# Rows of edges outside a visit's block left out of the gather, by an index past the table

**Profiler page.** One profiled execution on the slowest core, in us unless ns is written; L12 is line 12 of the kernel. 1 busy time (PEld: TensorE's weight loads), 2 busy tenths in 40 slices (PEclk: granted clock), 3 DMA queues, 4 the chain that ended last, 5 costly groups with the idle time before them and its releaser, 6 DMA issues. The chain is left out here.

```text
span 2206.2 us, 53834 instructions
## 1 busy us (share of the span) xinstructions
PE 1904.7 (86%) x14846; PEld 1297.9 (59%) x14847; DVE 1500.3 (68%) x4361; ACT 1133.9 (51%) x2499; POOL 871.1 (39%) x1357
## 2 busy tenths in 40 slices
PE   6999967555899999999997688846999999999997
PEld 4666645553588887888786455533455454445553
DVE  7988858887777777777776999966444443453333
ACT  4444521110578887788786666635343443443332
POOL 1020019990366666666663111102333333332332
PEclk9999987557999999999999899977999999999999
DMA  7454534410599999999997777754655655655541
GB/s 277 129 148 144 181 106 168 171 78 1 175 360 359 344 363 358 342 357 361 347 356 283 205 223 222 222 204 165 242 208 186 245 191 201 232 167 168 176 157 68
DMA packets 136017, 490.18 MB, mean 222 GB/s; under 512 B 17250, under 2 KB 17458, under 8 KB 133760
## 3 DMA queue, kind: packets, MB, share of 16 engines
q0 software_dynamic: 99168, 347.42, 46.1%
q1 hardware_dynamic: 36768, 141.71, 17.9%
HBM read 419.17 MB, written 81.17 MB: 227 GB/s over the span
## 5 line engine op out<-in xcount | busy, mean ns | idle before, releaser
L1117 PE MATMUL main_ps<-rows,O 128*128 128x256 f16 x4992 | 574.3, 273 | 47.9 <-DVE acc L1053 29.5
L1100 ACT ACTIVATE O<-O,pk 128x128 f16<-128x128 f16 x1664 | 499.9, 387 | 121.1 <-DVE O L1070 118.9
L1117 PEld LDWEIGHTS main_ps<-rows,O 128*128 128x128 f16 x4992 | 464.1, 98 | 115.2 <-DVE acc L1053 34.6
L1039 POOL DMA_INDIRECT rows<-projected,idx x416 | 395.4, 950 | 194.8 <-issue 85.0
L1074 DVE TENSOR_SCALAR O<-O,pk 128x128 f16<-128x128 f16 x1664 | 319.7, 267 | 14.8
L1802 PE MATMUL x_h<-w_p,gram 128*128 x1344 | 303.8, 383 | 18.0 <-ACT gram L1755 8.7
L1817 PE MATMUL x_o<-w_p,gram 128*128 x1344 | 308.0, 379 | 1.4 <-ACT gram L1771 1.4
L1851 PE MATMUL pj_ps<-gram,xsT 128*125 128x512 f16 x1200 | 270.4, 385 | 8.1 <-ACT xsT L400 4.1
L1802 PEld LDWEIGHTS x_h<-w_p,gram 128*128 128x128 f16 x1344 | 130.9, 99 | 168.4 <-issue 26.7
L1851 PEld LDWEIGHTS pj_ps<-gram,xsT 128*125 128x125 f16 x1200 | 163.7, 139 | 102.6 <-DVE gram L594 5.7
L1817 PEld LDWEIGHTS x_o<-w_p,gram 128*128 128x128 f16 x1344 | 129.2, 98 | 147.1 <-issue 1.6
(11 more groups left out here) (348 smaller groups left out, 2595.2 us busy)
## 6 DMA issues: line engine op xcount, KB each, us to landing
w_f<-in_L_ffn_W_dram SPq DMA_DIRECT2D x14, 2048.0 KB, 13.7
b_t<-in_L_ffn_b_dram SPq DMA_DIRECT2D x56, 512.0 KB, 3.7
projected_f<-xp_f POOLq DMA_DIRECT2D x25, 500.0 KB, 3.7
projected<-xp POOLq DMA_DIRECT2D x25, 500.0 KB, 4.6
out_dram<-n_x POOLq DMA_DIRECT2D x25, 500.0 KB, 8.0
x_after_gnn_normed<-PK POOLq DMA_DIRECT2D x25, 500.0 KB, 4.5
xt<-in_x_dram SPq DMA_DIRECT2D x24, 512.0 KB, 3.3
n_own<-projected_f SPq DMA_DIRECT2D x24, 512.0 KB, 6.5
```

The source lines that it names most:

```text
L1039: pool.indirect_dma_start(out=rows[:, 4 * p + k, :, :].rearrange("k n d -> k (n d)"), out_offset=None, in_=xp_d[:, :], in_offset=bass.Indi ...
L1100: ins = act.activation(O[:, k, 1 + HEADS + h, :], O[:, k, 0, :], ACT.Copy, scale=pk[:, p, k, w:w + 1])
L1117: pe.matmul(main_ps[:, h * C:(h + 1) * C], O[:, k, 1 + HEADS * a + h, :], rows[:, 4 * p + k, b, h * C:(h + 1) * C], start=first and h % 2 ...
```

**Old kernel.**

| what | value |
|---|---|
| time, median of 3 runs | 2209.82 us |
| the profiled execution: time / span | 2208.07 us / 2206.2 us |
| TensorE (PE), busy in the span | 1904.7 us (86%) |
| GpSimd (POOL), busy in the span | 871.1 us (39%) |
| gather stage, 576 to 1196 us: PE / POOL busy | 574.0 / 416.2 us of 620.0 |
| gather stage: VectorE (DVE) / ScalarE (ACT) busy | 476.7 / 499.9 us of 620.0 |
| gather stage: DMA share, rate | 0.96, 352 GB/s |
| indirect DMAs of the gather stage (L1039) | 416, issue to landing 5.9 us median |

**Task.**

```python
xp = (x @ W).reshape(N, H, C)                       # N 3125, H 4, C 256
src = concatenate([edge_index[0], loops]); dst = concatenate([edge_index[1], loops])
e = leaky_relu((xp * att_src).sum(-1)[src] + (xp * att_dst).sum(-1)[dst], 0.2)
ee = exp(e - segment_max(e, dst)[dst])
alpha = ee / segment_sum(ee, dst)[dst]
out = relu(segment_sum(xp[src] * alpha[:, :, None], dst) + bias)
x = x + out
x = x + experts(layernorm(x))                       # top 2 of 8 experts
```

**Patch.** With the edge numbers, VectorE works out which slots of a visit have a destination outside the visit's block, below 0 or at 125 and more, and adds 4096 to their source number (the table has 3125 rows). The fetch gets a bounds check at the last row that leaves such rows out; their places in the buffer keep what they held. In the first two groups, whose buffers have not been filled yet, the source number is cut to the last row instead, so that every place is written once.

```diff
+FAR = 4096.0
...
+            outV = cut(VP, 6 * ROW4, 2 * ROW4, None).rearrange("v (n a) -> v n a", n=2)
...
                         dve.tensor_copy(rowV, fV[:, 2:4, :]).then_inc(s_rowv, 1)
+                        dve.tensor_scalar(outV[:, 0, :], fV[:, 3, :], 0.0, FAR, ALU.is_lt, ALU.mult)
+                        link(dve.tensor_scalar(outV[:, 1, :], fV[:, 3, :], float(ROWS), FAR, ALU.is_ge, ALU.mult))
+                        link(dve.tensor_tensor(outV[:, 0, :], outV[:, 0, :], outV[:, 1, :], ALU.add))
+                        dve.tensor_tensor(fV[:, 0, :], fV[:, 0, :], outV[:, 0, :], ALU.add).then_inc(s_vals, 1)
...
                         if n == 0:
-                            pe.wait_ge(s_vals, 1)
+                            pe.wait_ge(s_vals, 2)
...
-                        pool.tensor_copy(idx[:, p, :], srcT[:, sl]).then_inc(s_idx, 1)
+                        if early(i, 2):
+                            pool.tensor_scalar(idx[:, p, :], srcT[:, sl], NODES - 1, None, ALU.min).then_inc(s_idx, 1)
+                        else:
+                            pool.tensor_copy(idx[:, p, :], srcT[:, sl]).then_inc(s_idx, 1)
...
                             pool.indirect_dma_start(
                                 out=rows[:, 4 * p + k, :, :].rearrange("k n d -> k (n d)"), out_offset=None, in_=xp_d[:, :],
-                                in_offset=bass.IndirectOffsetOnAxis(ap=idx[:, p, k:k + 1], axis=0)).then_inc(s_row[4 * p + k], 16)
+                                in_offset=bass.IndirectOffsetOnAxis(ap=idx[:, p, k:k + 1], axis=0),
+                                bounds_check=NODES - 1, oob_is_err=False).then_inc(s_row[4 * p + k], 16)
```

**After the run.** Run time went up by 1.0%.

With the change the kernel takes 2232.63 us (median, 2230.99 to 2237.39) against 2210.21 us of the kernel before in the same comparison: a ratio of 1.0105, 95% interval 1.0092 to 1.0117. It is slower by 22 us. The profiled execution after has a span of 2231.5 us, 25.3 us more than the one before.

| what | before | after |
|---|---|---|
| gather stage, first matmul of the first visit to the last visit's last matmul (starts) | 580.73 to 1198.84 us: 618.1 | 582.99 to 1222.47 us: 639.5 |
| GpSimd, first copy of source numbers to the last, 104 groups | 609.4 us | 632.7 us |
| spacing of these copies, median | 5.83 us | 6.09 us |
| bytes moved by all DMAs | 490.18 MB | 476.89 MB |
| DMA share and rate while GpSimd issues the gathers | 0.97, 353 GB/s | 0.92, 320 GB/s |

The account below looks back on a forecast made before the run. The prediction took TensorE and GpSimd to be almost equally slow in the gather stage, with the check slowing GpSimd. It summed 2210 + 2 (projection) + 15 to 30 us (stage), likeliest 2230 us, range 2211 to 2245.

Parts of the forecast that it names:

- What bounds the stage: Gather stage: TensorE, busy 574 of 620 us, and GpSimd, 5.82 us a group or 605 us, are almost equally slow.
- Fewer bytes free about 1 us: Gather stage: TensorE waits only 7.9 us for fetched rows, 6.6 in one wait, so fewer bytes free about 1 us.
- The check costs 27 us of GpSimd's time, or 39 with the register move: Gather stage: 416 fetches at 1006 instead of 942 ns cost GpSimd 27 us; 29 ns moves would make it 39.
- About 9 us to spare: Gather stage: GpSimd's 104 groups need 605 us but fill 614, so about 9 us of the check's cost is absorbed.
- The lead of eight buffers swallows some 3 us once: Gather stage: of the 18 to 30 us growth, the lead of eight buffers may swallow some 3 us once.
- About 2 us in the projection: Projection: four more VectorE operations, together about 2.2 us, precede the next tile's work; about 2 us come through.
- The sum: Whole kernel: 2210 + 2 + 15 to 30 us, likeliest 2230, range 2211 to 2245.
- The other side: Gather stage: check costs GpSimd nothing, shorter transfers remove last waits; at most 5 us, 2205 us; chance of faster 0.1.

**Why the prediction was right.**

The main cause of the 22 us: the bounds check makes each of the 416 gathers 56 ns longer on GpSimd and the way to the first gather of a group 0.08 us longer, and GpSimd, nearly level with TensorE before, became the slower of the two. With the check alone and every row still fetched, the kernel took 2235.6 us against 2212.2; with the check and the left-out rows kept, but one copy of source numbers for two groups of gathers, 2213.3.

- *What bounds the stage.* Forecast: TensorE and GpSimd are almost equally slow. Shown: with one copy for two groups, GpSimd's own pace is about 0.4 us a group shorter (the quickest tenth takes 10.8 us or less for two groups, and 5.77 or less for one before), and the kernel before did not move (2211.7 against 2212.2 us); with the check alone, which makes the median group 0.27 us longer, it lost 23.
- *Fewer bytes free about 1 us.* Forecast, because TensorE waited 1.3 us for rows apart from the start. Shown: 13.29 MB less, and the median landing time stays at 6.0 us. With one copy for two groups in both, the kernel with the rows left out took 2213.3 us, VectorE's four operations included, and the one that fetches them 2211.7. In the traces the stage is 2.9 us shorter with the rows left out in this pair, and 1.9 us in the pair that has the check and a copy for each group, while three stages without a check that fetch every row lie within 0.9 us of each other. So a gain of two or three microseconds is possible but not shown; one that repays the check can be ruled out.
- *The check costs 27 us of GpSimd's time, or 39 with the register move.* The forecast took 64 ns a gather from a later gather of this kernel, the experts', which had a check already; the gather of this stage grew by 56 ns in the median. The group's spacing grew by 0.26 us (5.83 to 6.09), which is 27 us in 104 groups. In the timeline the gaps between gathers stay at 0.30 us and only the gap at a group's beginning grows, by 0.08: the move showed once a group at most, not four times. That it is the move which makes these 0.08 us was not tested.
- *About 9 us to spare.* This term was too large. The forecast set 104 groups at 5.82 us against the 614 us that the gathers filled, and let the check use up the rest before the stage grew. By the copies, GpSimd's excess over its median spacing was 8.9 us before (609.4 less 103 times 5.83) and is still 5.4 after (632.7 less 103 times 6.09). So 3.5 us were swallowed, and GpSimd's work became 23.3 us longer. Most of the excess was never spare: 5.6 of the 8.9 us, and 4.5 of the 5.4, lie in the same three groups, in which GpSimd stands still before one gather, for 2.1 to 2.3 us before the change, while TensorE goes on. What stops it is not shown. The first of the three stops, before and after:

```profile
744.53 0.94 POOL L1039 DMA_INDIRECT rows<-projected,idx  x1 [2.21 <-issue]
```

```profile
752.50 1.00 POOL L1048 DMA_INDIRECT rows<-projected,idx  x1 [2.23 <-PE small_ps L1132]
```

- *The lead of eight buffers swallows some 3 us once.* Shown: about 2. GpSimd's work became 23.3 us longer and TensorE's stage 21.4; the lead of the gathers, from the end of an issue to the start of its visit, shrank from 7.0 to 5.5 us in the median, which is roughly the difference.
- *About 2 us in the projection.* Shown: with the four operations alone the kernel took 2.4 us longer; TensorE's new wait there is 1.90 us.
- *The sum.* 2 and 15 to 30 us were forecast, 20 the likeliest; 22 were measured; by the traces, the terms are 2 in the projection and 27 less 3.5 less 2 in the stage. The upper part of the range stood for the register move, which did not show, and the spare time was taken 5.5 us too large. The two errors pull opposite ways, so it is in part luck that the likeliest value came so near.
- *The other side*, a check that costs nothing because left-out rows save descriptors: the 14 visits that leave out more than 90 of their 128 rows, worked out from the input, keep GpSimd as long as those that leave out none, 1004 and 998 ns in the median.

The Trainium skill, "DMA: Bandwidth & Descriptors", section "SWDGE vs HWDGE vs iDMA", says that for DMAs issued from GpSimd a program on one of its cores computes the descriptors. The trace agrees as far as it goes: the gather holds GpSimd for 0.94 us without the check and 1.00 us with it, while the transfer itself lands about 6 us after the issue.

**What to carry to other kernels.**

Before an option is put on an instruction that is issued hundreds of times, see whether its issuer has time left: count its pace from one round to the next, gaps included, and compare that with the stage, not its busy share. Time that an issuer loses at the same places whatever its pace, like the three stops here, is not time left. Bytes taken out of a transfer can be worth little where the consumer hardly waits for them, here 1.3 us, however high the DMA share is. And when an engine has become the slower one, look for what it does beside the costly instruction: one copy and its wait for two groups instead of one gave the 20 us back.

**What the runs showed of the hardware that was not expected.**

A row left out is still a packet. The first two lines are the page's DMA packets before and after, the third those with the check alone:

```profile
DMA packets 136017, 490.18 MB, mean 222 GB/s; under 512 B 17250, under 2 KB 17458, under 8 KB 133760
```

```profile
DMA packets 136017, 476.89 MB, mean 214 GB/s; under 512 B 20498, under 2 KB 20706, under 8 KB 133760
```

```profile
DMA packets 136017, 490.18 MB, mean 220 GB/s; under 512 B 17250, under 2 KB 17458, under 8 KB 133760
```

The number of packets is the same, 136017; 3248 of them went under 512 bytes (the trace has them at 4 bytes), and 3248 rows of 4096 bytes are the 13.3 MB that are missing. So leaving a row out saves its bytes, but neither its packet nor, as the visits above show, time on GpSimd.

An engine can set the pace at a busy share of two thirds. In the changed kernel's stage GpSimd is busy for 438 of 638 us, 69%, and TensorE waits for it; the gaps of 0.30 us between gathers and 0.97 us after a copy make up the rest. The Trainium skill, "Perfetto Trace Analysis", section "Identifying the Most-Contended Engine", calls occupancy for GpSimd also a fair measure of how close it is to roofline; here the measurement differs, and it decides: the engine that sets the pace shows 69%. The same section calls occupancy misleading for the 16 DMA engines, and there the trace agrees: the share was 0.97 in the kernel before, 0.94 with the check alone and every row fetched, and 0.92 with the rows left out, and the last step did not shorten the kernel's time beyond the noise.

GpSimd stands still in the middle of the stage, always at the same gathers. Before the 114th, the 220th and the 326th it is idle for 2.0 us or more in all six traces, but for 0.93 us at the 220th in the changed kernel and in the one with the check alone. By the end of the visit that freed it, the buffer had then been free for over 3 us each time, so TensorE, which some of the brackets name, is not the reason. What is the reason was not tested.
